# Centering h by sums kept with the products of attention's outputs, with statistics, the addition of x and the fifth low part moved behind

### What does this kernel compute?

```python
x = x + xattn(layernorm(x), context)        # q, k normed per head, softmax(q k / 4) v
h = layernorm(x)                            # (x - mean) / sqrt(var + 1e-5)
cw = top6(softmax(h @ gate_w.T))            # weights of the experts, zero outside the top 6
y = sum_e cw[:, e] * (silu(h @ w_gate[e].T) * (h @ w_up[e].T)) @ w_down[e].T
out = x + y
```

### What does the change do?

VectorE's products of attention's sums with the softmax's inverse also give the row's sum of their results (`accum_out`), and x isn't added there. Since `xhat` is centered already, h minus its mean is `xhat` plus attention's output minus the output's mean. It is made in `hc`, partly after the first piece (256 columns), partly after the third. Statistics are taken of `hc` in one operation of 512 columns, after `hc`. The addition of x to the outputs (`x1`) comes after the low parts of h. ScalarE copies h's transpose (`ht`) directly behind each high part, and VectorE makes the low part from that copy rather than from PSUM. The low part of the fifth weight block moves from before the experts' routing to behind it. `keep_warm` runs 4 products instead of 8.

```diff
@@ -101,10 +101,11 @@
         x_in_sb, id32 = x_sb[:, :], identity[:, :]
         parity = sb("parity", [P, RH])
         x1 = sb("x1", [N, D])
-        xhat = sb("xhat", [N, D])
+        xhat, hc = sb("xhat", [N, D]), sb("hc", [N, D])
         ht = sb("ht", [P, KT, N])
         h_parts = [sb("h_hi", [P, KT, N], F32R), sb("h_lo", [P, KT, N], F32R)]
-        stats_h, mv_h, rstd_hb = sb("stats_h", [N, OUTS, 6]), sb("mv_h", [N, 2]), sb("rstd_hb", [N, 2])
+        stats_h, mv_h, rstd_hb = sb("stats_h", [N, 6]), sb("mv_h", [N, 2]), sb("rstd_hb", [N, 2])
+        added, mo = sb("added", [N, OUTS]), sb("mo", [N, HALVES])
         top_l, top_s = sb("top_l", [N, 8]), sb("top_s", [N, 8])
         neg_m, pinv = sb("neg_m", [N, 1]), sb("pinv", [N, 2])
         sc_ext = sb("sc_ext", [N, E + 2])
@@ -203,6 +204,7 @@
         v_copied, scores_done, probs_made, pv_done = sem("v_copied"), sem("scores_done"), sem("probs_made"), sem("pv_done")
         acc_copied, o_done = sem("acc_copied"), sem("o_done")
         o_inv_made, o_normed, x1_made = sem("o_inv_made"), sem("o_normed"), sem("x1_made")
+        mo_made, z_made = sem("mo_made"), sem("z_made")
         bn_h, var_h, rstd_h, hn_made = sem("bn_h"), sem("var_h"), sem("rstd_h"), sem("hn_made")
         ht_done, ht_made, h_hi_made, h_lo_made = sem("ht_done"), sem("ht_made"), sem("h_hi_made"), sem("h_lo_made")
         lg_done, lg_made, negm_made, pexp_made = sem("lg_done"), sem("lg_made"), sem("negm_made"), sem("pexp_made")
@@ -483,10 +485,6 @@
                 ks = slice(i * KT // 2, (i + 1) * KT // 2)
                 nc.scalar.activation(h_parts[0][:, ks, :].rearrange("p k t -> p (k t)"), ht_bank[:, i, 0:KT // 2 * N],
                                      ACT.Copy).then_inc(h_hi_made, 1)
-            for i in range(2):
-                ks = slice(i * KT // 2, (i + 1) * KT // 2)
-
-                sc.wait_ge(h_lo_made, i + 1)
                 nc.scalar.activation(ht[:, ks, :].rearrange("p k t -> p (k t)"), ht_bank[:, i, 0:KT // 2 * N], ACT.Copy).then_inc(ht_made, 1)
             split_hi(5)
             sc.wait_ge(negm_made, 1)
@@ -576,12 +574,9 @@
                 acc = turned_sums(b).rearrange("p (h v) -> p h v", v=QUAD)
                 nc.vector.reciprocal(o_inv[:, heads].unsqueeze(2), acc[:, :, HD:HV]).then_inc(o_inv_made, 1)
                 dve.wait_ge(o_inv_made, b + 1)
-                nc.vector.tensor_tensor(x1[:, cols].rearrange("p (h d) -> p h d", d=HD), acc[:, :, 0:HD],
-                                        o_inv[:, heads].unsqueeze(2).broadcast_to([N, len(groups) * GH, HD]), ALU.mult).then_inc(o_normed, 1)
-                dve.wait_ge(o_normed, b + 1)
-                nc.vector.tensor_tensor(x1[:, cols], x1[:, cols], x_in_sb[:, cols], ALU.add).then_inc(x1_made, 1)
-                dve.wait_ge(x1_made, b + 1)
-                nc.vector.bn_stats(stats_h[:, b, :], x1[:, cols]).then_inc(bn_h, 1)
+                nc.vector.scalar_tensor_tensor(x1[:, cols].rearrange("p (h d) -> p h d", d=HD), acc[:, :, 0:HD], 1.0,
+                                               o_inv[:, heads].unsqueeze(2).broadcast_to([N, len(groups) * GH, HD]), ALU.mult, ALU.mult,
+                                               accum_out=added[:, b:b + 1]).then_inc(o_normed, 1)
 
             def context_lo(i):
                 ks = slice(i * KT // 2, (i + 1) * KT // 2)
@@ -639,23 +634,38 @@
             split_lo(2)
             split_hi(3)
             split_lo(3)
-            for b in range(OUTS):
-                outputs(b)
-
-            dve.wait_ge(bn_h, OUTS)
+
+            first, second = slice(0, D // 2), slice(D // 2, D)
+            outputs(0)
+            dve.wait_ge(o_normed, 1)
+            nc.vector.tensor_scalar(mo[:, 0:1], added[:, 0:1], 1.0 / D, None, ALU.mult).then_inc(mo_made, 1)
+            dve.wait_ge(mo_made, 1)
+            nc.vector.scalar_tensor_tensor(hc[:, first], xhat[:, first], mo[:, 0:1], x1[:, first], ALU.subtract, ALU.add).then_inc(z_made, 1)
+            nc.vector.tensor_scalar(xhat[:, second], xhat[:, second], mo[:, 0:1], None, ALU.subtract).then_inc(z_made, 1)
+            outputs(1)
+            outputs(2)
+            dve.wait_ge(o_normed, OUTS)
+            nc.vector.tensor_scalar(mo[:, 1:2], added[:, 1:2], added[:, 2:3], 1.0 / D, ALU.add, ALU.mult).then_inc(mo_made, 1)
+            dve.wait_ge(mo_made, 2)
+            dve.wait_ge(z_made, 2)
+            nc.vector.tensor_scalar(hc[:, first], hc[:, first], mo[:, 1:2], None, ALU.subtract).then_inc(hn_made, 1)
+            nc.vector.scalar_tensor_tensor(hc[:, second], xhat[:, second], mo[:, 1:2], x1[:, second], ALU.subtract, ALU.add).then_inc(hn_made, 1)
+
+            def hidden_lo(i):
+                dve.wait_ge(ht_made, i + 1)
+                ks = slice(i * KT // 2, (i + 1) * KT // 2)
+                nc.vector.tensor_tensor(h_parts[1][:, ks, :], ht[:, ks, :], h_parts[0][:, ks, :].bitcast(F32), ALU.subtract).then_inc(h_lo_made, 1)
+
+            dve.wait_ge(hn_made, 2)
+            nc.vector.bn_stats(stats_h[:, :], hc[:, :]).then_inc(bn_h, 1)
+            hidden_lo(0)
+            dve.wait_ge(bn_h, 1)
             carry_wait()
-            nc.vector.bn_aggr(mv_h[:, :], stats_h[:, :, :].rearrange("p b s -> p (b s)")).then_inc(bn_h, 1)
-            dve.wait_ge(bn_h, OUTS + 1)
-            for i in range(2):
-                cols = slice(i * D // 2, (i + 1) * D // 2)
-                nc.vector.tensor_scalar(xhat[:, cols], x1[:, cols], mv_h[:, 0:1], None, ALU.subtract).then_inc(hn_made, 1)
+            nc.vector.bn_aggr(mv_h[:, :], stats_h[:, :]).then_inc(bn_h, 1)
+            dve.wait_ge(bn_h, 2)
             nc.vector.tensor_scalar(rstd_hb[:, 0:1], mv_h[:, 1:2], LN_EPS, None, ALU.add).then_inc(var_h, 1)
-            for i in range(2):
-                dve.wait_ge(h_hi_made, i + 1)
-                ks = slice(i * KT // 2, (i + 1) * KT // 2)
-                nc.vector.tensor_tensor(h_parts[1][:, ks, :].rearrange("p k t -> p (k t)"), ht_bank[:, i, 0:KT // 2 * N],
-                                        h_parts[0][:, ks, :].bitcast(F32).rearrange("p k t -> p (k t)"), ALU.subtract).then_inc(h_lo_made, 1)
-            split_lo(4)
+            hidden_lo(1)
+            nc.vector.tensor_tensor(x1[:, :], x1[:, :], x_in_sb, ALU.add).then_inc(x1_made, 1)
 
             dve.wait_ge(lg_done, 1)
             dve.wait_ge(rstd_h, 1)
@@ -683,6 +693,7 @@
             dve.wait_ge(cw_made, 1)
 
             nc.vector.tensor_scalar(cw[:, :], pexp[:, :], rstd_hb[:, 1:2], None, ALU.mult).then_inc(cw_made, 1)
+            split_lo(4)
             dve.wait_ge(cw_made, 2)
 
             def act_lo(j):
@@ -715,8 +726,9 @@
             act_lo(CHUNKS - 1)
 
             dve.wait_ge(d_done, CHUNKS - 1)
+            dve.wait_ge(x1_made, 1)
             nc.vector.tensor_tensor(x1[:, :], x1[:, :], y_bank[0:N, :], ALU.add).then_inc(x1_made, 1)
-            dve.wait_ge(x1_made, OUTS + 1)
+            dve.wait_ge(x1_made, 2)
             for i in range(2):
                 cols = slice(i * D // 2, (i + 1) * D // 2)
                 dve.wait_ge(y_done, i + 1)
@@ -871,14 +883,14 @@
             values(11)
             for b in range(1, OUTS):
                 turn(b)
-            keep_warm(8, g_bank[:, 1, :])
+            keep_warm(4, g_bank[:, 1, :])
 
 
             for i in range(2):
                 pe.wait_ge(hn_made, i + 1)
                 for n in range(KT // 2):
                     k = i * KT // 2 + n
-                    last = nc.tensor.transpose(ht_bank[:, i, n * N:(n + 1) * N], xhat[:, k * P:(k + 1) * P], id32[0:N, 0:N])
+                    last = nc.tensor.transpose(ht_bank[:, i, n * N:(n + 1) * N], hc[:, k * P:(k + 1) * P], id32[0:N, 0:N])
                 last.then_inc(ht_done, 1)
 
             def gate_logits():
```

### What did one profiled run look like?

How to read it: one execution, slowest core, us unless ns; L and a number is a source line. 1 busy time by engine, 2 the same in 40 slices (tenths; PEclk the granted TensorE clock), 3 DMA queues, 4 the chain that set the end, 5 groups by cost and what they waited for, 6 DMA issues and landing times.

```text
span 164.5 us, 2233 instructions; the slowest of 8 cores (146.9 to 164.5 us)
## 1 busy us (share of the span) xinstructions
PE 155.7 (95%) x869; PEld 110.8 (67%) x869; DVE 117.3 (71%) x138; ACT 93.5 (57%) x95; POOL 1.9 (1%) x18
## 2 busy tenths in 40 slices
PE   0979999999998999999999999999999999999993
PEld 0427568766764777777777777777777777777782
DVE  1356468999568757959879596995959779595331
ACT  3163630965885797668476665966668477620110
POOL 3000000000001000000000000000000000000000
PEclk9999888888888888888888888888888888888888
DMA  4999999993049999999999999999999100000001
GB/s 113 240 295 269 405 349 337 349 327 128 0 143 303 281 311 315 353 345 341 355 339 359 339 355 357 339 337 357 349 345 351 80 0 0 0 0 4 0 0 50
DMA packets 6387, 39.11 MB, mean 238 GB/s; under 512 B 830, under 2 KB 1030, under 8 KB 2154
## 3 DMA queue, kind: packets, MB, share of 16 engines
q1 hardware_dynamic: 6378, 38.98, 70.7%
HBM read 38.77 MB, written 0.20 MB: 237 GB/s over the span
## 4 chain that ended last, share of the span: by engine, by line
PE 89%; DMA 5%; DVE 2%; SPq 1%; issue 1%; ACT 0%
PE g_bank L904 21%; PE u_bank L904 21%; PE y_bank L925 19%; PE v_bank L762 6%; DMA ck<-in_ck 5%; PE s_bank L789 4%; PE k_bank L748 4%; PE acc_bank L808 3%; PE at_bank L915 3%; PE q_bank L731 3%; PE g_bank L954 1%; PE lg_bank L954 1%; SPq L301 1%; PE s_bank L819 1%; PE k_bank L738 1%; PE k_bank L773 1%
## 5 line engine op out<-in xcount | busy, mean ns | idle before, releaser
L530 DVE TENSOR_TENSOR w_lo<-raw,w_hi 128x2048 fp32r<-128x2048 f32 x33 | 74.6, 2282 | 0.1
L377 ACT ACTIVATE w_hi<-raw 128x2048 fp32r<-128x2048 f32 x29 | 55.4, 1915 | 12.5 <-PE y_bank L925 9.9
L691 DVE TENSOR_TENSOR a_lo<-at_bank,a_hi 128x400 fp32r<-128x400 f32 x11 | 6.3, 575 | 19.2 <-ACT a_hi L500 19.2
L500 ACT ACTIVATE a_hi<-at_bank 128x400 fp32r<-128x400 f32 x11 | 5.6, 505 | 24.8 <-PE at_bank L915 24.8
L925 PE MATMUL y_bank<-w_hi,a_hi 128*100 128x512 f32 x40 | 17.4, 435 | 0.0
L925 PE MATMUL y_bank<-w_lo,a_hi 128*100 128x512 f32 x40 | 17.3, 433 | 0.0
L925 PE MATMUL y_bank<-w_hi,a_lo 128*100 128x512 f32 x40 | 17.3, 433 | 0.0
L904 PE MATMUL u_bank<-w_hi,h_hi 128*100 128x512 f32 x44 | 16.0, 449 | 0.0
L904 PE MATMUL g_bank<-w_hi,h_hi 128*100 128x512 f32 x44 | 15.4, 436 | 0.3 <-ACT h_hi L484 0.3
L904 PE MATMUL u_bank<-w_lo,h_hi 128*100 128x512 f32 x44 | 15.3, 433 | 0.0
L904 PE MATMUL g_bank<-w_hi,h_lo 128*100 128x512 f32 x44 | 15.3, 433 | 0.0
(11 more groups left out here) (133 smaller groups left out, 189.6 us busy)
## 6 DMA issues: line engine op xcount, KB each, us to landing
raw<-in_w_moe SPq DMA_DIRECT2D x33, 1024.0 KB, 11.0
ck<-in_ck SPq DMA_DIRECT2D x4, 448.0 KB, 7.2
w_q<-in_w_qv SPq DMA_DIRECT2D x2, 512.0 KB, 11.0
w_v<-in_w_qv SPq DMA_DIRECT2D x2, 512.0 KB, 13.5
x_sb<-in_x SPq DMA_DIRECT2D x1, 200.0 KB
out<-x SPq DMA_DIRECT2D x2, 100.0 KB
gate_w<-in_gate SPq DMA_DIRECT2D x1, 32.0 KB, 13.1
```

The source lines that it names most:

```text
L377: nc.scalar.activation(part(u, 0)[:, :, :], raw[raw_index(u)][:, :, :], ACT.Copy).then_inc(hi_made, 1)
L500: nc.scalar.activation(a_parts[j % 2][0][:, :, :].rearrange("p k t -> p (k t)"), at_bank[:, j % 2, 0:FT * N], ACT.Copy).then_inc(a_hi_made, 1)
L530: nc.vector.tensor_tensor(part(u, 1)[:, :, :], raw[raw_index(u)][:, :, :], part(u, 0)[:, :, :].bitcast(F32), ALU.subtract).then_inc(lo_mad ...
L691: nc.vector.tensor_tensor(a[1][:, :, :].rearrange("p k t -> p (k t)"), at_bank[:, j % 2, 0:FT * N], a[0][:, :, :].bitcast(F32).rearrange(" ...
```

### How fast was the old version?

| what | value |
|---|---|
| device time, median of 3 runs | 150.38 us (149.93 to 151.07) |
| profiled execution, slowest core (core 7) | span 164.5 us, granted clock 0.830 |
| core 0 in the same execution | span 146.9 us, granted clock 1.000 |
| PE busy, core 7 | 155.7 us (95%) |
| DVE busy, core 7 | 117.3 us (71%) |
| ACT busy, core 7 | 93.5 us (57%) |
| low parts of weight blocks (L530, DVE), core 7 | x33, mean 2282 ns |
| second gate product (L904, 12 matmuls) in the chain of waits, core 0 | starts at 54.12, 2.76 us |
| high parts on ACT (L377), core 7 | x29, mean 1915 ns |

### What was expected?

VectorE was taken to bound the hand-over: 1.32 us of pairs off, aggregation 0.27 replaced by 0.2, some 0.1 added for kept sums, net about 1.2. So 150.4 - 1.2 = 149.2 us, range 148.4 to 150.2.

### What happened to the run time?

Run time went down by 1.0%.

| | before | after |
|---|---|---|
| device time, median | 150.44 us (149.93 to 151.07, 4 runs) | 148.76 us (148.51 to 149.27, 4 runs) |
| ratio after to before | | 0.9897, 95% interval 0.9863 to 0.9932 |
| core 0 of the profiled execution | 146.9 us, clock 1.000 | 145.9 us, clock 1.000 |
| reciprocal of the second piece to the first gate product, core 0 | 3.91 us | 2.60 us |
| first gate product to the end, core 0 | 99.22 us | 99.14 us |

A forecast was written before the change was run, and what follows sets the result against it.

The forecast's parts named there:

- TensorE has nothing to do there but to wait for VectorE: Before the first gate product on core 0: TensorE's eight warming products end at 45.91, centered h comes at 46.77 us.
- TensorE's chain to the end passes it on: After the hand-over: TensorE's work is one long chain, so what starts earlier should end earlier, by about 1.2 us.
- the kept sums: Sums kept with two of VectorE's products in the hand-over may add some 0.1 us.
- The sum: Hand-over from attention's last sums to the first gate product: net about 1.2 us saved, transposes starting at about 45.6.
- two pairs of an addition and a statistics operation: VectorE work on the last two 128-column parts: 0.66 us per pair, 1.32 us leaving the path.
- the aggregation against the small operation: VectorE before the subtraction: 0.27 us replaced by a single-column operation estimated at 0.2 us.
- The feared wait for the third turn: Attention's last piece: the third turn may not be there yet when VectorE asks for it; no size given.
- "within 1%": Whole kernel: the likeliest class, chance 0.61, from a likeliest gain of 0.8%.
- just fits before the first activations: VectorE's fifth low part, 2.28 us, moved later: activations estimated to end at 54.9, their transposes to start at 55.5.
- eight warming products would have stood in the way: TensorE before the transposes: eight would last until 45.9; four end near 45.0, leaving it free at about 45.6.
- The rival that didn't come: First gate product at half clock after the gap, with four fewer warming products: 2.8 us more, 152.0 us; slower's chance 0.05.

### Why was the prediction right, and where it was off?

**The main cause.** The kernel is 1.03% faster (interval 0.68 to 1.37%) because VectorE reaches the centered h 1.31 us sooner: from the reciprocal of attention's second piece to the first gate product it was 3.91 us and is 2.60. The prediction held that TensorE has nothing to do there but to wait for VectorE, that the gain is made there, and that TensorE's chain to the end passes it on. All of this is what the runs show: the rest of the span, from the first gate product to the end, took 99.22 us before and 99.14 after on core 0. With the additions of x and the statistics of the last two pieces put back (and eight warming products, so that the clock stays), the stretch is 3.76 us and the ratio to before 0.9968, with the mean still made from the kept sums. The other parts of the change without the new centering (the side parts: ScalarE's copies directly behind the high parts, the low parts of h made from them, the fifth low part behind the routing), at eight warming products, gave 1.0004.

One thing stays open here. The put-back work takes 1.16 us of the stretch, but from the second reciprocal to the end of core 0 it costs only 0.92: 103.13 us before, 101.74 after, 102.66 with it put back. Behind the stretch that kernel is faster, with chunks at 8.64 us instead of 8.68, and no run tried why. So the 1.31 us of the stretch are accounted for, but putting the work back returns only some two thirds of the 1.39 us that core 0 gained.

**The sum.** It had 1.32 us for two pairs of an addition and a statistics operation, 0.07 us for the aggregation against the small operation, and 0.1 us lost for the kept sums. These terms make 1.29 us; the prediction wrote "about 1.2", and no term stands for the difference. Measured, piece by piece on core 0: from the second reciprocal to the third 1.11 us before and 0.46 after, 0.65 less; from the third to the operation that gives the mean 1.21 and 0.57, 0.64 less; from there to the subtraction 0.27 and 0.25, 0.02 less; from the subtraction to the transposes 0.41 both times. That is 1.31 us. Of this, 1.15 us is the two pairs themselves (stretch 3.75 with them put back, 2.60 without), 0.17 less than their 1.32 in the sum. The other 0.15 us is mostly the aggregation, which starts 0.34 us after the last statistics, where the operation for the new mean starts 0.21 us after them.

**The steps that were off** are small and cancel in part: the pairs were put 0.17 us too high, the aggregation's place on the path (0.07 us for what gave some 0.15) too low, and the kept sums, put at 0.1 us, cost nothing. The product of 128 columns has the same 0.29 us with and without `accum_out`. The sum comes out in an operation of its own of 0.08 us (DVE_READ_ACCUMULATOR), but it starts before the product's end, and the operation behind the last product starts 0.33 us after the product's start, as the addition did before. The Trainium skill, VectorE: DVE Perf Modes, section "Two Vector instructions with no wait between them", says that an operation which also writes out its accumulator is two instructions; the trace agrees with its two records for each product. The feared wait for the third turn didn't come either: the third reciprocal has none.

**The class.** 149.2 us and the range held the median of 148.76, but "within 1%" was named likeliest, and the measured 1.03% lies just past it. 1.31 us of 150.44 are 0.87%, on the near side of that line. The interval holds both, so whether anything beside the 1.31 us was gained can't be told from these runs. Other runs point to the near side: next to a lower median of before (149.70 us), the changed kernel with only its fifth low part moved back had a ratio of 0.9922, a gain of 0.78%. The two medians of the main comparison differ by 1.68 us, 0.37 more than the stretch; a median of before that is high by chance would explain that (the same kernel had 149.70 and 149.51 in two later sets), but it isn't shown. What varies from core to core is when the stretch starts: on the eight cores of one execution after, the second reciprocal starts between 43.63 and 45.06 us, and the slowest core sets the time.

**The side parts.** That the fifth low part (2.28 us of VectorE) just fits before the first activations held: they end at 54.72 on core 0 (estimated 54.9) and their transposes start at 55.81. Put back ahead of the routing, it left the stretch at 2.60 us and the gain in place (ratio to before 0.9922). That eight warming products would have stood in the way held, at about the size of the prediction's own times (TensorE busy until 45.9, h ready at 45.6): with eight in the changed kernel the stretch is 0.24 us longer (ratio 0.9944).

**The rival that didn't come, and where it did.** The way to the slower side was a clock that falls after the idle stretch, at a cost of 2.8 us, with four warming products fewer. In the changed kernel the idle stretch shrank along with VectorE's work, from 0.86 to 0.42 us, and the clock stayed at 0.999 to 1.000 on all cores of the profiled execution. Four warming products with the longer VectorE work (in the kernel before with only the side parts, and in the changed kernel with additions and statistics put back) left TensorE idle for 1.57 to 1.72 us, and then the granted clock was 0.50 for some 3 to 7 us while TensorE worked, on seven of the sixteen cores of two profiled executions. These cores took 1.4 to 3.3 us longer from the first gate product to the end, around the 2.8 us of the prediction. In all eight executions of these two kernels at least one core had a mean clock of 0.989 or less; in the 43 of the other changed or partly changed kernels none lay below 0.997. No run has four warming products and an idle time between 0.42 and 1.57 us, so where between them the risk begins isn't known. The kernel before with only the side parts and four warming products was slower by 1.65%, and by nothing (1.0004) with eight. So the smaller number of warming products belongs to the shorter VectorE work: with the longer work it cost about 2.4 us (1.0165 against 1.0004, each to before in its own set, of 150 us). The Trainium skill, TensorE: Matmul & The Clock Gate, section "What's actually happening", has two clock states, 1.2 and 2.4 GHz, and recent activity that decides between them; the trace agrees with 0.50 and 1.00 in its clock column.

### What carries over to other kernels?

When TensorE waits for a chain of small VectorE operations, count each by the time from its start to the start of the next, and not by its width: an addition of 128 columns took 0.33 us so, one of 256 columns 0.46. Moving two pairs of an addition and a statistics operation behind the data that TensorE waits for took 1.15 us off its wait. Here the mean could be had from sums that a product keeps on its way, and the statistics taken later from the centered rows. Change filler work on TensorE only together with the wait that it fills, and look at the granted clock of every core after it: one core that falls sets the time.

### What did the runs show of the hardware that was not expected?

- After 1.57 to 1.72 us of idle time behind four warming products the clock didn't fall in the idle time but after it, under full work, on some cores and not on others of the same execution: spans of 149.5 and 147.5 us (cores 4 and 7) for the same idle time of 1.71 to 1.72 us. With eight products and 0.70 to 0.86 us of idle time no core had a mean clock below 0.997.
- `accum_out` on VectorE's product of 100x128 added a record of 0.08 us and nothing to the distance to the next operation (0.33 us).
- Eight products that a merged row shows as 1.89 us kept TensorE for 1.73 us (43.43 to the transposes' start at 45.16), as the modelled ends overlap.
- Chunks followed each other at 8.64 us in the two kernels with additions and statistics put back against 8.68 in the others (8.67 to 8.68), at the same clock; why is open.
